# Attention on one Trainium2 core: the softmax sums of two key tiles in one visit

## The chip, the cores and the metric

The kernel runs on one core of one Trainium2 chip. The metric is the device time in microseconds (us) of one execution. Three executions of the kernel before took 2118.14, 2120.54 and 2126.07 us, with a median of 2120.54 us. Engines are named as in the profile: PE is TensorE (PEld its weight loads), DVE is VectorE, ACT is ScalarE, POOL is GpSimd, SP issues the DMAs.

## The reference, cut to what matters

The program is one transformer layer on x of 8 x 256 tokens of 512 channels: a state space block, a cross attention and a block of experts, each added to x. The change touches the cross attention alone:

```
def xattn(q, k, v):                      # q: layer-normed x, k = v = ctx_2048
    b, d, m = q.shape;  c = v.shape[1];  h = 8
    qh, kh, vh = heads of q, k, v        # 8 heads of 32 rows in each sequence
    qk = einsum('bdm,bdn->bmn', qh, kh) / sqrt(32)
    sm = softmax(qk, axis=-1)            # over n, 512 keys
    return einsum('bmn,bcn->bcm', sm, vh)
```

In each head the 32 rows are the contracted channels and the 512 columns are the queries (m) or keys (n). The softmax is written out as a maximum over the keys, an exponential, a sum over the keys and a division.

## The kernel before, in words

`cross_attention` (from L1237) goes over 16 tiles of 128 rows, four heads each, in 16 steps and up to three more that wind down. All engines run the same step function in lock by semaphores. Four stages of different tiles overlap in one step k, in 16 slots, j = 0 to 15 (`NM`):

- **Scores for the maxima.** `maxima` (L1533) computes on PE queries x keys of tile k, one 512-column matmul a slot, into one of two PSUM banks `x_b_s`. DVE takes the row maximum of each (`TENSOR_REDUCE`, L1704). The matmul of slot j waits until DVE has finished the reduction of slot j-2.
- **The maxima as rows.** After slot 15, DVE splits the negated maxima into three bf16 parts (five small operations, L1724 to L1734) ahead of the next step's first reduction. PE transposes them in slot 2 (L1594, `x_b_turn`), and ACT copies them into the stacked query operand in slots 3 to 6 (L1640). In the first four steps DVE also clears a 32x2048 piece of the key operand there (L1736).
- **Scores again, transposed.** `scores` (L1546) computes keys x queries with the maximum subtracted, one 512-column matmul a slot, into `x_b_t`, three banks in turn and the bank of number 1 for the last of a tile. ACT takes the exponential of each (L1636) and writes `x_pt`. Slots 0 to 7 belong to the second half of tile k-2, slots 8 to 15 to the first half of tile k-1. In most slots the matmul waits for the exponential of three slots before, but in slot 9 it takes the bank of slot 7 and waits for the exponential of slot 7.
- **Values and sums.** For each of four key tiles i of 128 keys (`KT`), `values` (L1559) multiplies the exponentials of the four heads with the values into `x_b_pv`, and `sums` (L1570) multiplies them with ones into `x_b_sum`: four 128x32 weight tiles, side by side in the array's columns, one for each head, with 512 columns each. The profile records each such matmul twice, so four show as x8. Such a group is called a visit here. ACT copies `x_b_pv` in slot 10 and `x_b_sum` in slot 12.

The order on PE is written out by hand in the tensor engine's `step`: in each slot `maxima`, `scores`, and then a visit in every second slot. The other engines wait on semaphore counts, and none of their code is touched.

Of the kernel before, what the change touches and what calls it, by code (L numbers as in the profile page):

```python
# [14 lines left out]
KT = E // P  # L15
# [17 lines left out]
HH = P // XD  # L33
# [10 lines left out]
def after(eng, sem, value):  # L44

    if isinstance(value, int) and value <= 0:
        return
    eng.wait_ge(sem, value)
# [7 lines left out]
def back(g, s, d, n):  # L56

    return g + (s - d) // n, (s - d) % n
# [1165 lines left out]
def straight(step, steps, rounds, tail):  # L1224

    for k in range(steps * rounds):
        step(k // steps, k % steps, first=k < steps, last=k >= steps * (rounds - 1))
    for s in range(tail):
        step(rounds, s, tail=True)
# [7 lines left out]
def cross_attention(nc, sh):  # L1237
# [17 lines left out]
    with ExitStack() as ctx:  # L1255
# [59 lines left out]
        def known(first, s, d):  # L1315
            return not first or s >= d
# [10 lines left out]
        def bank(m):  # L1327

            return b_t[1 if m == NM - 1 else m % 3]

        def before_bank(m):

            return {0: -3, 1: 0, 2: -1, NM - 1: NM - 2}.get(m, m - 2)

        def slot(g, s, first, tail, j):

            d, m = (2, j + HALF_M) if j < HALF_M else (1, j - HALF_M)
            if not known(first, s, d) or (tail and s >= d):
                return None
            return d, m  # L1340

        def landed_strips(w, g, s):

            return 16 * PARTS * (g + (s >= READY[w]))
# [12 lines left out]
        with nc.Block() as block:  # L1357
# [165 lines left out]
            @block.tensor  # L1523
            def _(pe):
                def maxima(k, g, s, first, m):

                    i, j = m // KT, m % KT
                    if m == 0:
                        for w in range(2):
                            after(pe, stack_ld[w][s], landed_strips(w, g, s))  # L1530
                    if m >= 2 or known(first, s, 1):
                        pe.wait_ge(max_ok, NM * k + m - 1)
                    pe.matmul(b_s[m % 2][:, :], stack[0][0:PK, s, i, j * P:(j + 1) * P], stack[1][0:PK, s, i, :],  # L1533
                              start=True, stop=True).then_inc(s_ok, 1)

                def scores(k, s, first, d, m):

                    i, h = m // HH, m % HH
                    ps = (s - d) % NS
                    if i == 0:  # L1540
                        pe.wait_ge(nm_ok, HH * (k - d) + h + 1)
                        if h == 0 and first:
                            pe.wait_ge(ones_set, ps + 1)
                    if m >= 3 or known(first, s, d + 1):
                        pe.wait_ge(exp_ok, NM * (k - d) + before_bank(m))
                    pe.matmul(bank(m)[:, :], stack[1][:, ps, h, i * P:(i + 1) * P], stack[0][:, ps, h, :],  # L1546
                              start=True, stop=True).then_inc(t_ok, 1)

                def values(k, g, s, first, d, i):

                    gd, sd = back(g, s, d, NS)
                    pe.wait_ge(exp_ok, NM * (k - d) + HH * (i + 1))
                    if i == 0:
                        pe.wait_ge(v_ld[sd], 16 * (gd + 1))
                        if known(first, s, d + 1):
                            pe.wait_ge(pv_rd, k - d)
                    for h in range(HH):
                        c = slice(XD * h, XD * (h + 1))
                        mm = pe.matmul(b_pv[c, :], vt[:, sd, i, c], pt[:, i, h, :], start=(i == 0),  # L1559
                                       stop=(i == KT - 1), tile_position=(0, XD * h))  # L1560
                    if i == KT - 1:
                        mm.then_inc(val_ok, 1)

                def sums(k, s, first, d, i):

                    if i == 0 and known(first, s, d + 1):
                        pe.wait_ge(sum_rd, k - d)
                    for h in range(HH):
                        c = slice(XD * h, XD * (h + 1))
                        mm = pe.matmul(b_sum[c, :], sh.onesf[:, :], pt[:, i, h, :], start=(i == 0),  # L1570
                                       stop=(i == KT - 1), tile_position=(0, XD * h))
                    mm.then_inc(sum_ok, 1)

                def step(g, s, first=False, last=False, tail=False):
                    k = NS * g + s
                    for j in range(NM):
                        if not tail:
                            maxima(k, g, s, first, j)
                        at = slot(g, s, first, tail, j)
                        if at:  # L1580
                            scores(k, s, first, *at)
                        if j % HH in (1, 3):
                            d, i = (2, j // HH + 1) if j < 3 * HH else (1, 0)
                            if known(first, s, d) and not (tail and s >= d):
                                if j % HH == 1:
                                    values(k, g, s, first, d, i)
                                else:
                                    sums(k, s, first, d, i)
                        if j == 2 and known(first, s, 1) and not (tail and s >= 1):
                            pe.wait_ge(part_ok, NPART * k)  # L1590
                            if known(first, s, 2):
                                pe.wait_ge(nm_ok, HH * (k - 1))
                            for c in range(KT):
                                mm = pe.transpose(b_m[:, c, :], mrow[:, c, :], sh.ident_b[:, :])  # L1594
                            mm.then_inc(m_ok, 1)

                straight(step, NS, ROUNDS, 2)

            @block.scalar
# [570 lines left out]
```

## Time and profile before

| what | value |
| --- | --- |
| median of three runs | 2120.54 us |
| the profiled execution, its time | 2125.67 us |
| its span, first to last instruction | 2124.0 us |
| PE busy | 2020.4 us, 95% |
| DVE busy | 1494.0 us, 70% |
| ACT busy | 1259.1 us, 59% |
| mean granted TensorE clock | 0.973 |
| cross attention, about | 1642 to 1958 us of the span |
| its matmuls, first to last | 1642.0 to 1952.4 us |

"Busy" is the time in which an engine has an instruction at work. A PE matmul overlaps the next one, so busy PE isn't PE at its peak: what a matmul costs PE in a full stretch is the distance between two starts. The granted clock is told as a share of full speed, 1.0 for 2.4 GHz and 0.5 for 1.2 GHz.

### The profile page before, as it was taken

What the parts mean: (1) busy time and instruction counts of PE and PEld (TensorE: products, weight loads), DVE (VectorE), ACT (ScalarE), POOL (GpSimd) and SP (SyncE); (2) the same over time, 40 slices, a digit from 0 to 9 for tenths busy, and PEclk for the clock granted to TensorE, in tenths of its full rate; (3) what the DMA queues carried; (4) which work ended last, traced back from release to release, by engine and by line L of the source; (5) the groups of instructions that cost most, each with busy time, mean ns of one, the idle gap of its engine ahead of it and who ended that gap; (6) DMA issues with size and microseconds to landing.
All of it is one profiled execution on the core that took longest, in us unless ns stands there. A gap on an engine that the chain in (4) does not pass through costs nothing. (4 is left out here: it accounts for less than half of the span.)

```text
span 2124.0 us, 28788 instructions
## 1 busy us (share of the span) xinstructions
PE 2020.4 (95%) x9864; PEld 1547.5 (73%) x9864; DVE 1494.0 (70%) x2207; ACT 1259.1 (59%) x2514; POOL 908.2 (43%) x710
## 2 busy tenths in 40 slices
PE   5898997999999999999999999999998899998898
PEld 4676776888888888888888888888886333332677
DVE  5786876777777777768767777777775767763652
ACT  3455556665665765766665765766663467776332
POOL 1233343654654644645645545545543112223442
PEclk9999998999999999999999999999998799999899
DMA  5142325232233331235522323322315357763433
GB/s 162 43 144 84 88 92 167 71 90 58 82 103 91 90 87 61 82 117 168 163 68 64 92 72 102 116 67 62 100 53 134 101 148 181 176 174 91 150 99 100
DMA packets 204424, 222.70 MB, mean 105 GB/s; under 512 B 18428, under 2 KB 137596, under 8 KB 204024
## 3 DMA queue, kind: packets, MB, share of 16 engines
q1 hardware_dynamic: 204280, 220.86, 36.0%
q8 instruction: 80, 1.31, 0.3%
q14 instruction: 64, 0.52, 0.1%
HBM read 176.26 MB, written 44.55 MB: 104 GB/s over the span
## 5 line engine op out<-in xcount | busy, mean ns | idle before, releaser
L1151 DVE SCALAR_TENSOR_TENSOR s_cb<-b_hs,convp,s_cb 128x510 f32<-128x510 f32 (+2 forms) x384 | 286.6, 746 | 243.3 <-ACT s_cb L1029 234.2
L1099 POOL TENSOR_TENSOR s_h_lo<-s_hf,s_h_hi 128x512 fp32r<-128x512 f32 x128 | 167.0, 1305 | 368.9 <-ACT s_h_hi L1038 368.9
L1029 ACT ACTIVATE s_cb<-b_hs,convp 128x512 f32<-128x512 f32 x128 | 99.6, 778 | 309.4 <-PE b_hs L178 301.8
L1704 DVE TENSOR_REDUCE x_mx<-x_b_s 128x1 f32<-128x512 f32 x256 | 168.3, 686 | 79.0 <-PE x_b_s L1533 78.5
L1017 ACT ACTIVATE s_lm<-s_csl,cs 128x128 f32<-128x128 f32 x512 | 199.9, 390 | 0.0
L1636 ACT ACTIVATE x_pt<-x_b_t 128x512 f32<-128x512 f32 x256 | 148.3, 597 | 82.5 <-PE x_b_t L1546 78.8
L1201 DVE TENSOR_TENSOR s_lm<-s_lm,second_region 128x768 f32<-128x768 f32 x128 | 173.3, 1354 | 0.3 <-ACT s_lm L1061 0.3
L1084 POOL TENSOR_TENSOR s_w_lo<-s_raw,second_region 128x512 fp32r<-128x512 f32 x64 | 110.7, 1748 | 121.1 <-ACT second_region L998 121.1
L1157 DVE SCALAR_TENSOR_TENSOR s_xs<-s_xs,s_cb 128x512 f32<-128x512 f32 x128 | 97.1, 758 | 89.1 <-ACT s_xs L1052 89.1
L974 PE MATMUL s_b_y<-s_lm,s_xt 128*128 128x256 f32 x512 | 153.0, 381 | 0.0
L933 PE MATMUL s_b_out<-s_o_hi,s_h_hi 128*128 128x512 f32 x504 | 146.9, 413 | 0.0
L1533 PEld LDWEIGHTS x_b_s<-first_region,second_region 96*128 96x128 f32 x256 | 51.7, 202 | 127.8 <-DVE x_mx L1704 105.2
L1084 POOL TENSOR_TENSOR s_o_lo<-s_raw,s_o_hi 128x512 fp32r<-128x512 f32 x64 | 90.7, 1432 | 115.6 <-ACT s_o_hi L1007 115.6
L1533 PE MATMUL x_b_s<-first_region,second_region 96*128 96x512 f32 x256 | 124.4, 494 | 14.5 <-DVE x_mx L1704 11.1
L178 PE MATMUL b_hs<-first_region,second_region 128*128 128x512 f32 x512 | 130.3, 397 | 6.8 <-POOL s_w_lo L1084 6.8
L933 PE MATMUL s_b_out<-s_o_lo,s_h_hi 128*128 128x512 f32 x504 | 136.6, 393 | 0.0
L933 PE MATMUL s_b_out<-s_o_hi,s_h_lo 128*128 128x512 f32 x504 | 135.5, 391 | 0.0
L1052 ACT ACTIVATE s_xs<-s_cb 128x512 f32<-128x512 f32 x128 | 80.7, 630 | 90.6 <-DVE s_cb L1151 90.6
L178 PE MATMUL s_b_gate<-first_region,first_w_hi 128*128 128x512 f32 x512 | 128.5, 394 | 5.4 <-PEq L2066 5.4
L178 PE MATMUL b_hs<-first_region,first_w_hi 128*128 128x512 f32 x512 | 126.8, 390 | 0.0
L178 PE MATMUL s_b_gate<-first_region,second_region 128*128 128x512 f32 x512 | 126.4, 389 | 0.0
L1113 POOL TENSOR_TENSOR s_sqsum<-s_sqsum,s_sq 128x512 f32<-128x512 f32 x96 | 123.2, 1283 | 0.0
(238 smaller groups left out, 4909.2 us busy)
## 6 DMA issues: line engine op xcount, KB each, us to landing
s_csl<-decay_rows SPq DMA_DIRECT2D x128, 256.0 KB, 3.8
s_raw<-in_winT SPq DMA_DIRECT2D x124, 256.0 KB, 4.3
s_raw<-in_woutT SPq DMA_DIRECT2D x64, 256.0 KB, 4.3
cbt_rows<-b_cbt SPq DMA_DIRECT2D x16, 768.0 KB, 4.1
second_region<-cbt_rows SPq DMA_DIRECT2D x32, 384.0 KB, 5.1
b_raw<-in_winT SPq DMA_DIRECT2D x36, 256.0 KB, 4.9
first_region<-key_hi SPq DMA_DIRECT2D x32, 256.0 KB, 4.7
second_region<-query_hi SPq DMA_DIRECT2D x32, 256.0 KB, 5.7
```

Source lines behind the costliest of these rows:

```text
L178: mm = pe.matmul(bank[:, :], w[:, k, :], x[:, k, t], start=(i == 0 and k == 0), stop=(i == 2 and k == KT - 1))
L933: mm = pe.matmul(out_bank(s, i, tail)[:, :], a[:, q, j, t], b[:, j, :], start=(m == 0 and j == 0), stop=(m == 2 and j == HPG - 1))
L974: pe.matmul(b_y[:, t:t + S], xt[:, s2 % 2, 2 * b, :], lm[:, s2 % 2, b, 0:S], start=(b == 0), stop=False, skip_group_check=True)
L1017: act.activation(lm[:, s1 % 2, b, c * P:(c + 1) * P], csl[:, s1 % 4, at:at + P], ACT.Relu, bias=col, scale=-1.0).then_inc(fall_ok, 1)
L1084: pool.tensor_tensor(w, src, hi.bitcast(F32), ALU.subtract).then_inc(lo_ok, 1)
L1099: pool.tensor_tensor(h_lo[:, s2 // HPG, s2 % HPG, :], hf[:, s2 % 2, :], h_hi[:, s2 // HPG, s2 % HPG, :].bitcast(F32), ALU.subtract).then_i ...
L1113: pool.tensor_tensor(sqsum[:, :], sqsum[:, :], sq[:, :], ALU.add).then_inc(sum_ok, 1)
L1151: dve.scalar_tensor_tensor(out=o, in0=two(b_hs[s % 2][:, :])[:, :, 0:S - d], scalar=sh.convp[:, bass.ds(j, 1), CTAPS - 1 - d], in1=o, op0= ...
L1201: dve.tensor_tensor(m, m, cbt[:, s1, :], ALU.mult).then_inc(m_ok, 1)
L1533: pe.matmul(b_s[m % 2][:, :], stack[0][0:PK, s, i, j * P:(j + 1) * P], stack[1][0:PK, s, i, :], start=True, stop=True).then_inc(s_ok, 1)
L1636: act.activation(pt[:, i, h, :], bank(m)[:, :], ACT.Exp, scale=SCALE).then_inc(exp_ok, 1)
L1704: dve.tensor_reduce(mx[:, j, i:i + 1], b_s[m % 2][:, :], AX_X, ALU.max).then_inc(max_ok, 1)
```

## The change

The four sums visits of a step, in slots 3, 7, 11 and 15, become two. Slot 3 now takes the sums of key tiles 0 and 1 of tile k-2, slot 11 those of key tiles 2 and 3. Key tile 0 thus moves from slot 15 of the step before to slot 3, and key tile 2 from slot 7 to slot 11. The values stay where they were, in slots 1, 5, 9 and 13.

```
-                        if j % HH in (1, 3):
+                        if j % HH == 1:
                             d, i = (2, j // HH + 1) if j < 3 * HH else (1, 0)
                             if known(first, s, d) and not (tail and s >= d):
-                                if j % HH == 1:
-                                    values(k, g, s, first, d, i)
-                                else:
-                                    sums(k, s, first, d, i)
+                                values(k, g, s, first, d, i)
+                        if j in (3, 11) and known(first, s, 2) and not (tail and s >= 2):
+                            for i in range(KT // 2):
+                                sums(k, s, first, 2, j // 8 * KT // 2 + i)
```

PE has the same instructions, and DVE, ACT, POOL and SP have the same ones in the same order. Three places of a middle step on PE show what moves. In the rows, `x_b_s` is the score for the maxima, `x_b_t` the transposed score, `x_b_pv` a values visit and `x_b_sum` a sums visit.

PE before, from the values visit of slot 5 to that of slot 9:

```order
2177 L1559 MATMUL x_b_pv<-x_pt,x_vt 32x512 x4
2178 L1533 MATMUL x_b_s<-first_region,second_region 128x512
2179 L1546 MATMUL x_b_t<-second_region,first_region 128x512
2180 L1533 MATMUL x_b_s<-first_region,second_region 128x512
2181 L1546 MATMUL x_b_t<-second_region,first_region 128x512
2182 L1570 MATMUL x_b_sum<-x_pt,onesf 32x512 x4
2183 L1533 MATMUL x_b_s<-first_region,second_region 128x512
2184 L1546 MATMUL x_b_t<-second_region,first_region 128x512
2185 L1533 MATMUL x_b_s<-first_region,second_region 128x512
2186 L1546 MATMUL x_b_t<-second_region,first_region 128x512
2187 L1559 MATMUL x_b_pv<-x_pt,x_vt 32x512 x4
```

PE in the changed kernel, the same slots:

```order
2162 L1559 MATMUL x_b_pv<-x_pt,x_vt 32x512 x4
2163 L1533 MATMUL x_b_s<-first_region,second_region 128x512
2164 L1546 MATMUL x_b_t<-second_region,first_region 128x512
2165 L1533 MATMUL x_b_s<-first_region,second_region 128x512
2166 L1546 MATMUL x_b_t<-second_region,first_region 128x512
2167 L1533 MATMUL x_b_s<-first_region,second_region 128x512
2168 L1546 MATMUL x_b_t<-second_region,first_region 128x512
2169 L1533 MATMUL x_b_s<-first_region,second_region 128x512
2170 L1546 MATMUL x_b_t<-second_region,first_region 128x512
2171 L1559 MATMUL x_b_pv<-x_pt,x_vt 32x512 x4
```

The sums visit of slot 7 is gone, and four pairs of scores stand in a row.

PE before, from slot 15 over the step's boundary to slot 1:

```order
2200 L1533 MATMUL x_b_s<-first_region,second_region 128x512
2201 L1546 MATMUL x_b_t<-second_region,first_region 128x512
2202 L1570 MATMUL x_b_sum<-x_pt,onesf 32x512 x4
2203 L1533 MATMUL x_b_s<-first_region,second_region 128x512
2204 L1546 MATMUL x_b_t<-second_region,first_region 128x512
2205 L1533 MATMUL x_b_s<-first_region,second_region 128x512
2206 L1546 MATMUL x_b_t<-second_region,first_region 128x512
2207 L1559 MATMUL x_b_pv<-x_pt,x_vt 32x512 x4
```

PE in the changed kernel, the same slots:

```order
2184 L1533 MATMUL x_b_s<-first_region,second_region 128x512
2185 L1546 MATMUL x_b_t<-second_region,first_region 128x512
2186 L1533 MATMUL x_b_s<-first_region,second_region 128x512
2187 L1546 MATMUL x_b_t<-second_region,first_region 128x512
2188 L1533 MATMUL x_b_s<-first_region,second_region 128x512
2189 L1546 MATMUL x_b_t<-second_region,first_region 128x512
2190 L1559 MATMUL x_b_pv<-x_pt,x_vt 32x512 x4
```

The visit of slot 15 is gone as well, so slots 14, 15, 0 and 1 have no visit between them.

PE in the changed kernel, slots 2 and 3 of the next step (before, the last row had x4):

```order
2191 L1533 MATMUL x_b_s<-first_region,second_region 128x512
2192 L1546 MATMUL x_b_t<-second_region,first_region 128x512
2193 L1594 MATMUL x_b_turn<-ident_b,x_mrow 128x128 x4
2194 L1533 MATMUL x_b_s<-first_region,second_region 128x512
2195 L1546 MATMUL x_b_t<-second_region,first_region 128x512
2196 L1570 MATMUL x_b_sum<-x_pt,onesf 32x512 x8
```

The double visit stands behind the scores of slot 3, and another one behind those of slot 11.

## Rows read from the trace of the kernel before

**Rows 1.** The page, part 1: busy time, share of the span, instructions.
```profile
PE 2020.4 (95%) x9864; PEld 1547.5 (73%) x9864; DVE 1494.0 (70%) x2207; ACT 1259.1 (59%) x2514; POOL 908.2 (43%) x710
```
**Rows 2.** Busy time by stretch, each from slot 2 to slot 2.
```profile
core 0: us, PE busy (x) PEld busy (x) DVE busy (x) ACT busy (x) POOL busy (x), PEclk, DMA share, GB/s
1676.89:1697.58 20.69, 19.02 (x101) 7.28 (x101) 14.35 (x27) 12.86 (x23) 1.83 (x2) 0.92 0.40 104
1697.58:1718.33 20.75, 19.10 (x101) 7.32 (x101) 14.50 (x28) 12.87 (x23) 1.83 (x2) 0.92 0.44 116
1718.33:1737.49 19.16, 19.09 (x100) 7.18 (x100) 13.15 (x27) 12.91 (x23) 4.36 (x4) 0.91 0.66 169
1737.49:1913.95 176.46, 176.04 (x1005) 67.83 (x1001) 125.00 (x256) 128.78 (x229) 41.84 (x38) 1.00 0.71 178
```
**Rows 3.** Timeline of PE, one middle step: start us, us, what.
```profile
1772.78 0.50 PE L1533 MATMUL x_b_s<-first_region,second_region 96*128 96x512 f32 x1
...
1775.21 0.50 PE L1533 MATMUL x_b_s<-first_region,second_region 96*128 96x512 f32 x1
1775.55 0.40 PE L1546 MATMUL x_b_t<-second_region,first_region 128*128 128x512 f32 x1
1775.79 0.40 PE L1533 MATMUL x_b_s<-first_region,second_region 96*128 96x512 f32 x1
...
1776.36 1.06 PE L1559 MATMUL x_b_pv<-x_pt,x_vt 128*32 128x512 f32 x8
1777.35 0.50 PE L1533 MATMUL x_b_s<-first_region,second_region 96*128 96x512 f32 x1
...
1780.05 0.40 PE L1533 MATMUL x_b_s<-first_region,second_region 96*128 96x512 f32 x1
1780.49 0.47 PE L1546 MATMUL x_b_t<-second_region,first_region 128*128 128x512 f32 x1
...
1786.15 0.50 PE L1533 MATMUL x_b_s<-first_region,second_region 96*128 96x512 f32 x1
...
1790.42 0.50 PE L1533 MATMUL x_b_s<-first_region,second_region 96*128 96x512 f32 x1
```
**Rows 4.** Timeline of ACT, slots 4 to 9 of the same step.
```profile
1776.04 0.60 ACT L1636 ACTIVATE x_pt<-x_b_t 128x512 f32<-128x512 f32 x1 [0.51 <-PE x_b_t L1546]
1776.67 0.59 ACT L1640 ACTIVATE second_region<-x_b_turn 32x512 fp32r<-32x512 bf16 x1
...
1779.75 1.85 ACT L1636 ACTIVATE x_pt<-x_b_t 128x512 f32<-128x512 f32 x3
```
**Rows 5.** Timeline of DVE, from slot 14 over the step's boundary.
```profile
1786.69 1.29 DVE L1704 TENSOR_REDUCE x_mx<-x_b_s 128x1 f32<-128x512 f32 x2 [0.67 <-PE x_b_s L1533]
1788.02 0.20 DVE L1724 TENSOR_SCALAR x_mrow<-x_mx 128x16 bf16<-128x16 f32 x1
...
1789.02 1.28 DVE L1704 TENSOR_REDUCE x_mx<-x_b_s 128x1 f32<-128x512 f32 x2
```
**Rows 6.** Timeline of PE in the first steps with sums.
```profile
1680.69 0.63 PE L1546 MATMUL x_b_t<-second_region,first_region 128*128 128x512 f32 x1
...
1685.99 0.39 PE L1546 MATMUL x_b_t<-second_region,first_region 128*128 128x512 f32 x1
...
1697.58 0.50 PE L1533 MATMUL x_b_s<-first_region,second_region 96*128 96x512 f32 x1 [1.67 <-DVE x_mx L1704]
...
1699.02 1.93 PE L1570 MATMUL x_b_sum<-x_pt,onesf 128*32 128x512 f32 x8
```
**Rows 7.** Timeline of DVE at the boundary ahead of 1697.58.
```profile
1695.04 1.76 DVE L1736 MEMSET first_region<- 32x2048 f32 x1 [0.48 <-issue]
```
**Rows 8.** Timeline of PE, the last three visits of the stage.
```profile
1950.09 1.06 PE L1570 MATMUL x_b_sum<-x_pt,onesf 128*32 128x512 f32 x8
1951.10 1.06 PE L1559 MATMUL x_b_pv<-x_pt,x_vt 128*32 128x512 f32 x8
1951.98 1.04 PE L1570 MATMUL x_b_sum<-x_pt,onesf 128*32 128x512 f32 x8
```

## The prediction, made before the changed kernel ran

> **What bounds the kernel now.** I read the page first: PE is busy for 95% of the span, DVE for 70% and ACT for 59% [rows 1]. Such averages hide the stage, so I cut the cross attention into stretches that begin with the score for the maxima in slot 2. The ten middle steps take 176.46 us, 17.65 each, with PE busy for 176.04 us at the full granted clock [rows 2]. By that view PE alone is the bound, and whatever a visit costs less on PE would be a gain. The reader is to see, though, that ACT is busy for 128.78 and DVE for 125.00 us of these same 176.46. That is 73 and 71% on average, and the question is whether the slack is there in every piece of the step.
>
> The third view is the timeline of one middle step. In slots 4 to 7 the starts are even: from the score of slot 4 at 1775.21 to that of slot 6 at 1777.35 are 2.14 us [rows 3]. A matmul in a row costs 0.24 us (1775.55 to 1775.79). Four of them are 0.94 to 0.96 us, and 2.14 less 0.94 leaves 1.20 us for one visit with what it takes to go in and come out. One place is uneven: the transposed score of slot 9 starts at 1780.49, 0.44 us behind its neighbour at 1780.05 where 0.24 are usual [rows 3]. PE waits 0.20 us there, in each middle step. What ends that wait is on ACT: a row of three exponentials, of slots 7, 8 and 9, starts at 1779.75 and takes 1.85 us, so the first is done at 1780.36, and 0.13 us later slot 9's matmul starts [rows 3, 4]. That is the bank that slots 7 and 9 share. ACT itself has been without a pause since 1776.04: exponential, copy of a turned maximum (0.59), exponential, copy, up to slot 7 [rows 4]. So between slot 4 and slot 9 ACT sets the pace already now, and PE just fills the same time.
>
> **What a merged visit gives back on PE.** The last visits of the stage stand without scores between them: values at 1951.10, sums at 1951.98 [rows 8]. A second group of four behind a first one costs 0.88 us there. This pair is values and sums, not sums and sums, and it is the only such pair in the trace. A visit by itself costs 1.20, so each merging spares PE 0.32 us of work. The bounds of the second group are 0.44 us (if the second group could use the array twice as well, half of the row) and 1.20 (nothing spared). I take 0.88, as the row is the same kind of group in the same place of the array. Two mergings in 16 steps would thus be worth 32 x 0.32 = 10.2 us, if PE were the bound wherever work is taken out.
>
> The Trainium skill, page "TensorEngine Tiling (Array Packing)", section "Key Properties", says that a change of the tiling mode drains TensorE. By that rule half of the switches into and out of the sums' column tiles go, and the change is a gain of that size. The trace shows the 0.32 us that would go, but not that anybody who waits would be helped by it.
>
> **What is taken out, and from where.** Work leaves slots 7 and 15 and arrives in slots 11 and 3.
>
> Slot 7. From the transposed score of slot 4 (1775.55) to that of slot 9 (1780.49) are 4.94 us [rows 3]. ACT's chain in it is: 0.49 until the exponential of slot 4 starts, four exponentials and three copies up to 1780.36, and 0.13 to slot 9 [rows 4]. It begins with slot 4's score and has none of the sums in it. After the change PE would be ready for slot 9 after 4.94 - 0.20 - 1.20 = 3.54 us, and ACT lets it go after 4.94 as before. So this visit is paid now with waiting time: the gain is 0. In its bounds 0 is one end, and 0.3 the other (should the copies run a little closer).
>
> Slot 15. From the score of slot 14 (1786.15) to that of slot 2 in the next step (1790.42) are 4.27 us [rows 3]. DVE in between: its reduction of slot 14 starts at 1786.69, two of them take 1.29, the five small operations stand from 1788.02 to 1789.02, where the reduction of slot 0 starts, 0.64 long [rows 5]. It ends at 1789.66, and with 0.09 us from a reduction's end to the score that waits for it slot 2 could start at 1789.75. (The 0.09 is my estimate from the first steps: the score at 1697.58 was released by a DVE reduction [rows 6].) PE needs 4.27 - 1.20 = 3.07 us without the visit, the chain on DVE 3.60. So 0.67 us are gained and the rest is a wait on DVE.
>
> Slots 3 and 11. Each grows by 0.88. In slot 3 ACT has nothing to do meanwhile (it paused 0.51 us ahead of slot 4's exponential [rows 4]) and DVE neither, as the next scores stand behind the visit in PE's queue. In slot 11 nothing waits on PE's behalf either, so both are paid in full: 1.76 us.
>
> One middle step: 1.76 - 0 - 0.67 = +1.09 us, and ten of them +10.9.
>
> The three steps from 1676.89 to 1737.49. At the boundaries at 1697.58 and 1718.33 DVE also clears a piece of the key operand for 1.76 us [rows 7], and PE waits 1.67 us for DVE with the visit still there [rows 6]. Taking slot 15's visit out gives 0. Slot 7's gives 5.30 - 4.94 = 0.36, since slot 4 to slot 9 took 5.30 us there [rows 6]. Two steps so: 2 x (1.76 - 0.36) = +2.8. The third ends at an ordinary boundary: 1.76 - 0.67 and some 0.2 in slots 4 to 9, +0.9.
>
> From slot 2 of the last step with scores (1913.95) to the end. The very last visit gets two key tiles. The values ahead of it wait for an exponential in any case, so its 0.88 us are in the open. Five other double visits (two in the last step, two in the first that winds down, one in the second) add 4.4 us more at most, and five single ones (two at boundaries without reductions, three in slot 7) go, each for a part of 1.20. I take +2.5, with 1 and 5 as ends.
>
> Sum: 10.9 + 2.8 + 0.9 + 2.5 = 17.1 us. The profiled execution took 2125.67 us with a span of 2124.0, 0.2% above the median of 2120.54, so its own time would become 2142.8. From the median I forecast 2137.6 us, slower by 0.8%. Nothing behind the attention covers it, since the experts' matmuls start only when the stage is over. The waits that are added stand on PE only, in slots 0 to 2 and 9. Queued behind them are the scores and the values visit, and whoever waits for these is already counted, as the chains of ACT and DVE themselves are what holds PE.
>
> **The rivals.**
>
> A. PE is the bound throughout, and ACT and DVE make up in a longer stretch what they lack in a short one. Then all 32 mergings pay: 2120.5 - 10.2 = 2110.3 us, faster by 0.48%. For it speaks PE's 176.04 of 176.46 us. Against it stands the wait of 0.20 us in slot 9, which says that there is no slack in slots 4 to 9. It decides if slot 9 starts less than 4 us after slot 4. By the drain rule of the Trainium skill named above this is what should come.
>
> B. The double visit is cheaper than 0.88, say 0.44 for its second group. A middle step then costs 0.88 - 0.67 = +0.21, all together with the first and last steps some +5: 2125.5 us. Against it is the pair at 1951.10 [rows 8].
>
> C. The clock. At 1697.58 PE had waited 1.67 us, and behind it the granted clock was down: a sums visit took 1.93 us instead of 1.06 [rows 3, 6], and those steps have a mean granted clock of 0.92 [rows 2]. After the change PE waits up to 4.94 - 3.54 = 1.4 us in each step ahead of slot 9, in pieces, and 3.60 - 3.07 = 0.53 at the boundary. If the clock falls to 1.2 GHz behind each of them as it did there, for a stretch that costs about 1.7 us (19.16 - 17.65 = 1.5 in the third of the early steps, more where a double visit lies in it), then 12 steps add 20 us: 2158 us. Against it: the waits of 0.2 us never did it, and 1.4 in pieces lies between.
>
> **How the numbers follow.** My forecast gets 0.68, A 0.07, B 0.13, C 0.12. What a measurement of this kernel can tell from no change is about 0.5%, or 10.6 us. Slower by more is my forecast and C, 0.80. A lies at the edge, and a bit of it with something spared beyond makes faster 0.05. The rest, B and what remains of A, is no change, 0.15. The forecast's own range, by its bounds (0.3 in slot 7 for 13 steps, 1 to 5 at the end), is 2131 to 2142. The range that holds 8 in 10 reaches down to B and up to a C in some of the steps: 2126 to 2150 us.
>
> **What would show it.** In the changed profile: a step of 18.7 us in the middle stretch, against 17.65. From slot 4 to slot 9's transposed scores still 4.9 us, with a wait of about 1 us or more there for ACT. From slot 14 to slot 2 of the next step 3.6 us, with a wait for a reduction of DVE. A double sums visit about 0.88 longer than a single one (2.08 against 1.20 with going in and coming out). PE's busy share lower, with waits for `x_mx` and `x_pt` listed that are hardly there now. I'm wrong if slot 9 comes earlier than 4.9 us after slot 4, if the second group takes much less than 0.88, or if the granted clock of the middle stretch isn't 1.00.

## The result and the profile after

The changed kernel took 2147.18, 2142.25 and 2143.59 us, median 2143.59 against 2120.54. The ratio is 1.0102, with a 95% interval from 1.008 to 1.0124: slower, by more than the 0.5% that can be told from no change. The profiled execution took 2147.18 us against 2125.67, +21.5 us. The forecast was +17.1 and 2137.6 us, so the direction came as forecast, the waits of a middle step too, and the forecast reached three quarters to four fifths of the loss. What it lacked lies in the wind-down.

First the busy time by stretch, cut at slot 2 as in [rows 2], which are the same four stretches of before:

```profile
core 0: us, PE busy (x) PEld busy (x) DVE busy (x) ACT busy (x) POOL busy (x), PEclk, DMA share, GB/s
1678.61:1701.18 22.57, 19.20 (x101) 7.56 (x101) 14.45 (x27) 12.86 (x23) 1.83 (x2) 0.92 0.38 101
1701.18:1723.90 22.72, 19.34 (x100) 7.08 (x100) 14.50 (x28) 12.86 (x23) 1.83 (x2) 0.92 0.35 100
1723.90:1742.60 18.70, 17.68 (x101) 6.91 (x101) 12.61 (x27) 12.86 (x23) 4.36 (x4) 1.00 0.64 169
1742.60:1929.50 186.90, 176.69 (x1003) 69.06 (x1001) 124.89 (x257) 128.10 (x229) 41.82 (x38) 1.00 0.66 167
```

The ten middle steps take 186.90 us against 176.46, 18.69 each against 17.65. PE's busy time in them is within 0.7 us of before (176.69 against 176.04), and so are those of DVE and ACT. All that was added is time in which PE stands still, 10.2 us, where it was 0.4. Who it waits for is on the page of waits for this stretch (in total us, times, longest; PEld is the weight load ahead of the matmul, and a wait on it also lies beside a visit that still runs):

```profile
PEld x_b_s L1533 <- DVE x_mx L1704: 44.7, 70, 0.9
...
PEld x_b_t L1546 <- ACT second_region L1640: 10.5, 10, 1.1
PE x_b_t L1546 <- ACT x_pt L1636: 7.7, 10, 0.8
...
PE x_b_s L1533 <- DVE x_mx L1704: 1.8, 10, 0.2
```

Two waits of PE itself are new on this page, each once a step: 0.8 us for an exponential and 0.2 us for a row maximum. (The 0.20 us of before in slot 9 shows only in the starts [rows 3].) The timeline of PE in one middle step shows where they stand. It answers to [rows 3]:

```profile
1757.68 0.50 PE L1533 MATMUL x_b_s<-first_region,second_region 96*128 96x512 f32 x1
...
1759.05 0.48 PE L1533 MATMUL x_b_s<-first_region,second_region 96*128 96x512 f32 x1 [0.18 <-DVE x_mx L1704]
...
1761.27 0.50 PE L1533 MATMUL x_b_s<-first_region,second_region 96*128 96x512 f32 x1
...
1762.71 1.93 PE L1570 MATMUL x_b_sum<-x_pt,onesf 128*32 128x512 f32 x16
1764.56 0.50 PE L1533 MATMUL x_b_s<-first_region,second_region 96*128 96x512 f32 x1
1764.90 0.40 PE L1546 MATMUL x_b_t<-second_region,first_region 128*128 128x512 f32 x1
...
1767.48 0.39 PE L1546 MATMUL x_b_t<-second_region,first_region 128*128 128x512 f32 x1
1767.97 0.50 PE L1533 MATMUL x_b_s<-first_region,second_region 96*128 96x512 f32 x1
...
1768.56 0.49 PE L1533 MATMUL x_b_s<-first_region,second_region 96*128 96x512 f32 x1
1769.84 0.47 PE L1546 MATMUL x_b_t<-second_region,first_region 128*128 128x512 f32 x1 [0.78 <-ACT x_pt L1636]
```

- Slot 4 to slot 9, transposed scores: 1764.90 to 1769.84, 4.94 us, to the hundredth what it was before [rows 3], though a visit was taken out between them. Slot 9's score starts 1.28 us behind its neighbour at 1768.56, where 0.24 are usual, so PE stands 1.04 us for ACT there, where it stood 0.20.
- Slot 14 to slot 2: 1757.68 to 1761.27, 3.59 us against 4.27. DVE's chain below ends there.
- A double visit: 1762.71 to 1764.56, 1.85 us up to the next score, where a single one has 0.99 (1776.36 to 1777.35 in [rows 3]). The second group costs 0.86.

ACT's timeline over the same slots, for [rows 4]:

```profile
1765.39 0.60 ACT L1636 ACTIVATE x_pt<-x_b_t 128x512 f32<-128x512 f32 x1 [1.37 <-PE x_b_t L1546]
1766.01 0.59 ACT L1640 ACTIVATE second_region<-x_b_turn 32x512 fp32r<-32x512 bf16 x1
...
1769.10 1.09 ACT L1636 ACTIVATE x_pt<-x_b_t 128x512 f32<-128x512 f32 x2
```

ACT now stands for 1.37 us during the double visit of slot 3 (0.51 before), and then works without a pause from 1765.39 on. The exponentials of slots 7 and 8 start at 1769.10, and slot 9's matmul 0.74 us later. A chain that begins only when PE hands out slot 4's score can't use the pause ahead of it.

DVE's timeline over the boundary, for [rows 5]:

```profile
1758.21 1.29 DVE L1704 TENSOR_REDUCE x_mx<-x_b_s 128x1 f32<-128x512 f32 x2 [0.67 <-PE x_b_s L1533]
...
1760.54 1.97 DVE L1704 TENSOR_REDUCE x_mx<-x_b_s 128x1 f32<-128x512 f32 x3
```

The reduction of slot 14 starts 0.53 us behind its score, two reductions and the five small operations follow up to 1760.54, and the first of three reductions, slot 0's, is done at about 1761.20, 0.07 us ahead of slot 2's score. That is the forecast chain. Most of PE's wait in this piece falls ahead of slot 0's score (1759.05), which waits for the reduction of slot 14.

Where the 21.5 us of the profiled execution stand:

| stretch | before, us | after, us | difference | forecast |
| --- | --- | --- | --- | --- |
| up to the first score of the attention | 1642.03 | 1643.21 | +1.2 | 0 |
| from there to slot 2 of the first step with sums | 34.86 | 35.40 | +0.5 | 0 |
| three early steps | 60.60 | 63.99 | +3.4 | +3.7 |
| ten middle steps | 176.43 | 186.90 | +10.5 | +10.9 |
| from there to the last visit's start | 38.06 | 44.28 | +6.2 | +2.5, with the next row |
| the last visit, two key tiles | | | +0.9 | |
| the rest | | | -1.2 | 0 |

### The profile page after: what moved, and what is told of

The parts are those of the page before. It is cut to its first block and busy times, and to the rows that moved or that the text cites. A ratio compares the mean times of both kernels' runs of the same rounds, so it can differ in the third digit from the quotient of the medians.

```text
span 2145.5 us, 28788 instructions
## 1 busy us (share of the span) xinstructions
PE 2021.2 (94%) x9864; PEld 1548.6 (72%) x9864; DVE 1494.4 (70%) x2207; ACT 1258.4 (59%) x2514; POOL 908.6 (42%) x710
```

## The experiments

Each time is stated against the median of the kernel before on the same chip, and lengths of steps come from the trace of each kernel. Rows of busy time by stretch have the columns of the first fence above.

### Each half of the change alone

`only_slot7`: the sums of slot 7 join those of slot 11, slot 15 stays.

```
-                        if j in (3, 11) and known(first, s, 2) and not (tail and s >= 2):
-                            for i in range(KT // 2):
-                                sums(k, s, first, 2, j // 8 * KT // 2 + i)
+                        if j % HH == 3 and j != 7:
+                            d, tiles = {3: (2, (1,)), 11: (2, (2, 3)), 15: (1, (0,))}[j]
+                            if known(first, s, d) and not (tail and s >= d):
+                                for i in tiles:
+                                    sums(k, s, first, d, i)
```

> Half of the change: the sums visit of slot 7 joins that of slot 11, the one of slot 15 stays. Theory (the time between slot 4 and slot 9 is set by ACT's chain, so nothing is gained where the visit leaves, and 0.86 to 0.88 us are paid where it arrives): a middle step of 18.5 us against 17.65, slot 4 to slot 9 still 4.94 us, the whole kernel slower than before by about 13 us. Rival (PE is the bound, a merging spares 0.32 us of it): a middle step of 17.3 us, the kernel faster by 5 us.

Measured: 2136.25 us against 2123.25, ratio 1.0061 (1.0044 to 1.0079), +13 us. The ten middle steps:

```profile
1738.74:1923.67 184.93, 176.38 (x1004) 68.83 (x1000) 124.91 (x256) 128.07 (x229) 41.86 (x38) 1.00 0.67 169
```

18.49 us a step, +0.85: the whole price of the second group, nothing gained.

`only_slot15`: key tile 0 moves from slot 15 into slot 3, slots 7 and 11 stay.

```
-                        if j in (3, 11) and known(first, s, 2) and not (tail and s >= 2):
-                            for i in range(KT // 2):
-                                sums(k, s, first, 2, j // 8 * KT // 2 + i)
+                        if j in (3, 7, 11) and known(first, s, 2) and not (tail and s >= 2):
+                            for i in {3: (0, 1), 7: (2,), 11: (3,)}[j]:
+                                sums(k, s, first, 2, i)
```

> The other half: key tile 0 moves from slot 15 into the visit of slot 3, slots 7 and 11 stay as before. Theory (from slot 14 to slot 2 of the next step DVE's chain of 3.60 us takes the place of PE's 4.27): a middle step of 17.65 + 0.87 - 0.67 = 17.85 us, the kernel slower than before by 3 to 7 us, most of it in the first steps and the wind-down. Rival (PE is the bound): 17.3 us and faster by 5 us. Second rival (the price is that of a double visit as such): the same loss as for the other half, some 10 us each.

Measured: 2128.95 us, ratio 1.0026 (1.0015 to 1.0038), +5.7 us.

```profile
1739.80:1918.05 178.25, 175.88 (x1003) 68.05 (x1000) 124.92 (x257) 128.65 (x229) 41.87 (x38) 1.00 0.70 175
```

17.83 us a step, +0.18, with 3.60 us from slot 14 to slot 2 and 4.94 from slot 4 to slot 9. Two equal mergings cost 0.85 and 0.18: the price isn't that of a double visit as such but of the place that is left. Together they make +1.03, and the full change has +1.04. In time the two halves are 18.7 us together, and the full change 21 to 23 us in the two comparisons that were made.

### ACT's chain

`after_copies` and `before_copies`: the changed kernel and the kernel before, with ACT's four copies of the turned maxima in other slots. They are needed only from slot 8 on.

```
-                        if 3 <= j < 3 + HH and known(first, s, 1) and not (tail and s >= 1):
-                            h = j - 3
+                        if j in (3, 5, 7, 8) and known(first, s, 1) and not (tail and s >= 1):
+                            h = (3, 5, 7, 8).index(j)
```

> The changed kernel, with ACT's four copies of the turned maxima in slots 3, 5, 7 and 8 in place of 3, 4, 5 and 6. One copy of 0.6 us is then ahead of slot 7's exponential in place of three. Theory: slot 9 waits 1.2 us less for ACT, until PE or DVE holds it after some 3.9 us; a middle step of 17.6 to 17.8 us against 18.69, and the kernel 11 to 14 us faster than the changed one, so slower than before by 8 to 12. Rival (slot 9 waits for something else, or the clock or the double visit itself is the price): no difference from the changed kernel beyond 2 us.

Measured: 2128.03 us, ratio 1.002 (1.0009 to 1.0031), so 4.8 us above before, and some 17 below the changed kernel. A middle step takes 17.69 us, a full 1.00 less than with the copies in slots 3 to 6:

```profile
1737.00:1913.87 176.87, 174.38 (x1003) 68.34 (x1001) 124.94 (x257) 126.91 (x229) 42.01 (x38) 1.00 0.70 176
```

The step came as expected, the whole kernel was expected some 5 us slower than it was. The wind-down makes the difference. It had been taken as in the changed kernel, 7.1 us longer than before, and here it is 2.3 longer (1913.87 to 1953.37 and 0.9 for the last visit), since PE's wait of 1.83 us for ACT in it, and the fall of the clock behind it, don't come. The section on the wind-down has that. It is the clearest evidence for ACT: PE's order was left alone, and three copies that come later on another engine gave back most of the loss. Slot 4 to slot 9 falls from 4.94 to 4.01 us, and slot 14 to slot 2 stays at 3.60.

> The kernel before with ACT's copies in slots 3, 5, 7 and 8. Theory: only the 0.20 us that PE waits ahead of slot 9 goes; a middle step of 17.45 us, the kernel 2 to 3 us faster than before, 0.1%. Rival: ACT isn't what slot 9 waits for, and nothing changes.

Measured: 2117.74 us, ratio 0.9975 (0.9963 to 0.9987), faster than before by 5.5 us, and so the best kernel of this study that does all the work. A middle step takes 17.37 us, 0.27 less: the 0.20 of the wait and 0.07 of a slower start of the visit behind it. The ten steps give 2.7 us in all, expected were 2 to 3 for the kernel. The interval reaches from 2.8 to 7.9 us. In the trace the three early steps are also 0.35 us shorter (60.25 against 60.60) and the part from slot 2 of the last step with scores to the last visit 0.48 (37.58 against 38.06), 3.5 us together, which lies within it.

```profile
1737.24:1910.98 173.74, 173.74 (x1005) 67.86 (x1001) 124.95 (x256) 126.89 (x229) 41.91 (x38) 1.00 0.71 181
```

PE is busy for all of it, and `before_both` below shows that a lighter DVE changes nothing here. Still a merging doesn't pay in this form: `after_copies` is `before_copies` with the two mergings, and its step is 0.32 us longer (17.69 against 17.37). The mergings give back 0.74 us from slot 4 to slot 9 (4.75 to 4.01) and 0.67 from slot 14 to slot 2, and cost 1.7 in slots 3 and 11.

### Is merging worth something where nobody else is late?

`after_both` and `before_both`: the copies as above, and DVE's row maximum over 256 of the 512 keys, which leaves half of that work out. The softmax then subtracts another offset.

```
-                            dve.tensor_reduce(mx[:, j, i:i + 1], b_s[m % 2][:, :], AX_X, ALU.max).then_inc(
+                            dve.tensor_reduce(mx[:, j, i:i + 1], b_s[m % 2][:, 0:E // 2], AX_X, ALU.max).then_inc(
```

> The changed kernel with both waits eased: ACT's copies in slots 3, 5, 7 and 8, and DVE's row maxima taken over the first 256 of 512 keys, which leaves half of that work out. Theory (a merging spares PE 0.33 us of work, and is a gain where PE is the bound): a middle step of 16.8 us, 0.64 below the kernel before with the same two edits. Rival (ACT's wait for slot 9 or the granted clock hold it still): 17.3 us or more.

> The kernel before with the same two edits, ACT's copies in slots 3, 5, 7 and 8 and DVE's row maxima over 256 of 512 keys. Theory: PE was the bound already with the copies moved, so DVE's lighter work changes nothing in a middle step: 17.45 us, as with the copies alone. Rival (DVE holds PE in some slot): a step shorter than that by 0.1 us or more.

Measured: after_both 2117.14 us against 2123.79, ratio 0.9971 (0.9958 to 0.9983), before_both 2111.42 us, ratio 0.994 (0.9925 to 0.9954). `before_both` has 17.37 us a step, exactly that of `before_copies`, as expected (17.45 had been expected for both). `after_both` has 17.15, better by 0.22 where 0.64 was expected.

This pair also gives DVE's part. `after_copies` and `after_both` differ in DVE's work alone, and the step falls from 17.69 to 17.15 us, while between `before_copies` and `before_both` the same edit gives nothing. Slot 14 to slot 2 falls from 3.60 to 3.22 us, and slot 4 to slot 9 from 4.01 to 3.78:

```profile
1780.30 0.50 PE L1533 MATMUL x_b_s<-first_region,second_region 96*128 96x512 f32 x1
...
1783.52 0.50 PE L1533 MATMUL x_b_s<-first_region,second_region 96*128 96x512 f32 x1
```

In the timeline of `after_both` slot 9's score still stands 0.40 us behind its neighbour:

```profile
1772.81 0.49 PE L1533 MATMUL x_b_s<-first_region,second_region 96*128 96x512 f32 x1
1773.14 0.40 PE L1546 MATMUL x_b_t<-second_region,first_region 128*128 128x512 f32 x1
1773.38 0.39 PE L1533 MATMUL x_b_s<-first_region,second_region 96*128 96x512 f32 x1
1773.78 0.47 PE L1546 MATMUL x_b_t<-second_region,first_region 128*128 128x512 f32 x1
```

`after_both_banks`: in addition the three banks of the transposed scores strictly in turn over all tiles, so that each score waits for the exponential of three slots before, slot 9's too.

```
-            return b_t[1 if m == NM - 1 else m % 3]
+            return b_t[(NM * t + m) % 3]
...
-                        pe.wait_ge(exp_ok, NM * (k - d) + before_bank(m))
-                    pe.matmul(bank(m)[:, :], stack[1][:, ps, h, i * P:(i + 1) * P], stack[0][:, ps, h, :],
+                        pe.wait_ge(exp_ok, NM * (k - d) + m - 2)
+                    pe.matmul(bank(k - d, m)[:, :], stack[1][:, ps, h, i * P:(i + 1) * P], stack[0][:, ps, h, :],
```

> The changed kernel with both waits eased as before (ACT's copies in slots 3, 5, 7 and 8, DVE's row maxima over 256 of 512 keys) and, in addition, the three banks of the transposed scores taken strictly in turn, so that slot 9 waits for the exponential of slot 6 and not of slot 7. With the first two edits alone a middle step took 17.14 us where 16.8 were expected, and slot 9's score started 0.14 us behind the end of slot 7's exponential. Theory (the shared bank holds the rest of the gain): a middle step of 16.8 to 16.9 us, 0.5 below the 17.37 of the kernel before with the two edits. Rival (the two banks of the scores for the maxima hold it, as a pair of scores costs 1.03 us in slots 6 and 7 where PE would take 0.94): 17.05 us or more.

Measured: 2114.01 us against 2122.68, ratio 0.9955 (0.9941 to 0.9969), and a middle step of 16.90 us:

```profile
1732.15:1901.10 168.95, 168.95 (x1005) 69.03 (x1001) 88.13 (x257) 125.89 (x229) 41.85 (x38) 1.00 0.74 185
```

So with ACT, DVE and the shared bank out of the way, PE is busy throughout, and the two mergings save 17.37 - 16.90 = 0.47 us a step, out of the 0.68 that two entries and exits are worth by the rows (2 x (1.20 - 0.86)). The 17.37 is that of `before_both`, which doesn't have the edit of the banks. PE has no idle time in it (173.73 us busy in ten steps of 173.73), so the edit should give nothing there, but no run shows it. The saving exists, and in the changed kernel the waits for ACT and DVE take it.

The other 0.21 us stand in slots 8 and 0. Behind slot 7's transposed score at 1772.18 come

```profile
1772.40 0.48 PE L1533 MATMUL x_b_s<-first_region,second_region 96*128 96x512 f32 x1
1772.72 0.40 PE L1546 MATMUL x_b_t<-second_region,first_region 128*128 128x512 f32 x1
```

so slot 8's pair takes 0.54 us where others in a row take 0.47. Slot 0's, from 1780.44 to 1781.05, takes 0.61. In both places the weight load of the score for the maxima starts within 0.1 us of the end of DVE's reduction of two slots before. In slot 8 it is listed with a wait of 0.25 us for `x_mx`, with DVE's work halved already.

With the first two edits alone it isn't worth having as a whole: `before_both` beats `after_both` by 5.7 us, since the three early steps (58.77 us against 54.10) and the wind-down (39.34 against 37.60, and 0.9 for the last visit) lose more than the 2.2 us that the middle gains.

### The wind-down

`after_again` is the changed kernel once more. `tail_single` is the changed kernel with the single visits of before in the two steps that wind down, but for one double visit that is left in slot 3 of the first:

```
-                        if j in (3, 11) and known(first, s, 2) and not (tail and s >= 2):
+                        if not tail and j in (3, 11) and known(first, s, 2):
                             for i in range(KT // 2):
                                 sums(k, s, first, 2, j // 8 * KT // 2 + i)
+                        if tail and j % HH == 3:
+                            d, tiles = {3: (2, (0, 1) if s == 0 else (1,)), 7: (2, (2,)), 11: (2, (3,)),
+                                        15: (1, (0,))}[j]
+                            if s < d:
+                                for i in tiles:
+                                    sums(k, s, first, d, i)
```

> The changed kernel once more, for its time beside the others on one chip and for a second trace of its first steps and its wind-down. In the first trace the part behind slot 2 of the last step with scores was 7.1 us longer than before, with TensorE at half clock for 6.8 us of it, where 2.5 were forecast. If the clock's fall belongs to the order of work, it comes again at the same place, behind ACT's wait of 1.83 us in the first step of the wind-down. If it was chance, that part is some 3 us shorter here. The whole kernel slower than before by 20 to 23 us.

> The changed kernel with single visits in the two steps that wind down (one double visit is left in slot 3 of the first of them), as the kernel before has them. Theory (double visits there delay exponentials and the last output, and ACT, then DVE idle): the part behind slot 2 of the last step with scores 3 to 5 us shorter than in the changed kernel, without the fall of the clock, and the whole kernel faster than the changed one by as much. Rival (the wind-down is bound by ACT, whose work is the same): less than 1.5 us.

Measured: after_again 2145.27 us against 2123.79, ratio 1.0097 (1.0081 to 1.0113), tail_single 2142.06 us, ratio 1.0082 (1.0065 to 1.0099). By time they differ by 3.2 us with intervals that overlap, so the traces decide. From slot 2 of the last step with scores to the start of the last visit the kernel before takes 38.06 us, the changed one 44.28 and 42.73 in its two traces, and `tail_single` 39.75. The last visit's second group, 0.9 us, is spared too. The first step that winds down, from slot 4 on, in the kernel before:

```profile
1933.02 0.73 PE L1546 MATMUL x_b_t<-second_region,first_region 128*128 128x512 f32 x2
...
1938.07 0.47 PE L1546 MATMUL x_b_t<-second_region,first_region 128*128 128x512 f32 x1 [0.65 <-ACT x_pt L1636]
```

And in the first trace of the changed kernel:

```profile
1950.34 0.73 PE L1546 MATMUL x_b_t<-second_region,first_region 128*128 128x512 f32 x2
...
1952.82 0.73 PE L1546 MATMUL x_b_t<-second_region,first_region 128*128 128x512 f32 x2 [0.33 <-ACT x_pt L1636]
1955.38 0.77 PE L1546 MATMUL x_b_t<-second_region,first_region 128*128 128x512 f32 x1 [1.83 <-ACT x_pt L1636]
1956.08 1.94 PE L1559 MATMUL x_b_pv<-x_pt,x_vt 128*32 128x512 f32 x8
```

And busy time by stretch, from `after_again` around the same place:

```profile
1928.41:1951.69 23.28, 22.09 (x132) 8.30 (x132) 11.05 (x22) 16.28 (x30) 6.00 (x5) 1.00 0.18 54
1951.69:1959.71 8.02, 6.19 (x30) 1.66 (x30) 0.00 (x0) 5.93 (x11) 3.78 (x4) 0.79 0.54 162
1959.71:1971.14 11.43, 9.98 (x64) 3.03 (x64) 3.37 (x10) 7.30 (x14) 3.81 (x4) 1.00 0.19 49
```

From slot 4 to slot 9 are 5.04 us, and before 5.05: ACT's chain again, and slot 7's visit is paid with waiting, 1.83 us in one piece where it was 0.65. Here there are no scores for the maxima between the others, and PE gets to the end of its work sooner than in a middle step. Behind the wait the values visit takes 1.94 us in place of 1.06: TensorE has fallen to its lower level, 1.2 GHz. From slot 9 to the start of the last visit the kernel before takes 13.91 us, the changed one 18.40 and 16.89. In both traces of the changed kernel and in that of `only_slot7`, which has the same wait of 1.83 us, the clock falls there, so the fall came again at its place as expected. In `after_copies` no wait of the wind-down is longer than 0.94 us, and the clock doesn't fall. In `tail_single` the longest such wait is 0.65 us, and the granted clock stays at 1.00:

```profile
1926.24:1949.52 23.28, 22.09 (x135) 8.30 (x132) 11.05 (x22) 16.27 (x30) 5.92 (x5) 1.00 0.19 52
1949.52:1965.99 16.47, 15.82 (x97) 4.34 (x101) 3.37 (x10) 13.35 (x25) 7.63 (x7) 1.00 0.37 114
```

The part is shorter by 4.5 us than in the first trace and by 3.0 than in the second, 5.4 and 3.8 with the last visit. That is about the theory's 3 to 5, and the rival's 1.5 falls. How much of it is the clock and how much the later visits, these runs don't part.

## Why the prediction was right or wrong, point by point

- **PE's busy share isn't the bound in slots 4 to 9.** Right. 4.94 us before and after, and the copies moved on ACT gave 1.00 us a step back. PE would have been ready after 3.90 us (4.94 less the wait of 1.04), not after 3.54: slot 8's score stands 0.49 us behind the one at 1767.48 where 0.24 are usual, and with DVE's work halved 0.22. Behind ACT's longer chain that cost nothing.
- **The second group of a double visit, 0.88 us from one row [rows 8].** 0.86 us, right.
- **Slot 7 gains 0.** Right: `only_slot7` has +0.85 a step, 0.86 paid and 0.01 gained.
- **Slot 15 gains 0.67.** Right: 4.27 became 3.59, `only_slot15` has +0.18 a step, and with DVE's work halved 3.60 became 3.22.
- **A middle step, +1.09.** +1.04, ten of them +10.5 for 10.9.
- **The early steps, +3.7.** +3.4 in sum, but not one by one: +1.9 and +2.0 where 1.4 was forecast, and -0.5 where +0.9 was. The sum is near by luck, as the two misses go against each other. In the first two, slots 2 to 4 with the double visit grew by 1.63 us (in the first from 3.20, 1676.89 to 1680.09, to 4.83, 1678.61 to 1683.44) where 0.88 were forecast: in the second the double visit lies wholly at the lower level and takes 3.54 us, 1.92 at the full clock. In the third the granted clock stayed at 1.00, where it had been 0.91 [rows 2], and it did so in all five traces of kernels with slot 15's visit gone and DVE's work whole. In `after_again` they are 65.31 us together, +4.7: the first two steps differ by up to 1.3 us from trace to trace. The forecast took the clock's stretches as fixed.
- **The end, +2.5 with 1 and 5 as ends.** This term was mis-sized: +7.1 and +5.5 in the two traces. It was put together from counts, without laying out ACT's chain in the step that winds down as was done for a middle step. That chain is as long there (5.04 us), so the "part of 1.20" that slot 7's visit was to give back is 0, and without scores for the maxima PE meets it with a wait of 1.83 us. The fall of the clock behind it wasn't in the term either. In the profiled execution this term is 4.6 us above its forecast, and the whole is 4.4 above.
- **The range.** The median of 2143.59 us lies within the 8 in 10 (2126 to 2150) and above the forecast's own 2131 to 2142. By the bounds that it names (0.3 in slot 7 for 13 steps, 1 to 5 at the end) that would be 2132.2 to 2140.1.
- **Rival A, PE as the bound.** Wrong, though the drain that the Trainium skill tells of ("TensorEngine Tiling (Array Packing)", section "Key Properties") fits the measured saving: with the other waits gone, half of the sums' switches less were worth 0.47 us a step. The rule holds as far as the rows go, and isn't what decides.
- **Rival B, a cheap second group.** Wrong, 0.86.
- **Rival C, the clock.** Wrong for the middle steps, where PE stands 1.04 us and not 1.4, 0.78 of it in one idle piece, and the granted clock is 1.00 over all ten. In the wind-down the wait came in a piece of 1.83 us, and there the clock fell. The rival had the mechanism and looked for it in the wrong steps. In the first two early steps its "more where a double visit lies in it" came true.

What stays open: 0.21 us of the 0.68 that two mergings should save in a step. They stand in slots 8 and 0, where four pairs come in a row. The waits point to the two banks of `x_b_s`, but no run has a third bank there. Why the clock fell behind some waits and not behind others stays open too. The +1.2 us ahead of the attention and the -1.2 behind it are in parts that the change doesn't touch, and no run was made on them.

## What to carry to other kernels

A busy share of 100% says that an engine has no time left over, not that it is the bound: work that is taken out of a piece in which another engine's chain is as long is replaced by waiting. Before work is moved, lay out for the piece that it leaves and for the piece where it arrives which chain ends last. The piece that it leaves gives back only what the next longest chain allows, here nothing of 1.20 us in one place and 0.67 in the other, and the piece where it arrives takes its full price. And do so for the steps at either end of the loop too, where less work covers a wait and a wait in one piece can take the clock with it.

## What the runs showed of the hardware that was not expected

- The length of a wait in one piece doesn't by itself tell whether the clock falls. Waits of 1.83 us in the wind-down were followed by TensorE's lower level in three traces of three, and the ten waits of 0.78 us in the middle steps never were, nor the three of 1.01 to 1.04 us ahead of the early steps of `before_both`. Between these it isn't as plain. Ahead of the first early step PE waited 1.67 to 2.40 us in ten traces, and the granted clock of the step was 0.85 to 0.92 in all. Ahead of the third it waited 1.65 us in the kernel before, and the clock fell (0.91), but 2.40 us in the changed kernel (at 1723.90), and the next 18.70 us have a granted clock of 1.00. `after_again` has 1.00 there too, in 18.68 us, while the two steps ahead of it took 22.67 and 23.96.
- Four 128x32 tiles with 512 columns each take 0.86 us behind another such group and 1.20 us on their own between scores, so going from full-array scores into such a group and back adds 0.34 us.
